# Two pre-norm blocks with attention and routed attention: GpSimd adds the key blocks of routed probabilities, the last attention layer keeps its values stationary, router and weight loads rebuilt

## The chip, the cores and the metric

The kernel runs on one Trainium2 chip, on 8 cores. Each core takes two of the 16 sequences (batches 0 and 1 below) and works alone. The time is in device microseconds, of the slowest core. A core has the engines TensorE (PE), VectorE (DVE), ScalarE (ACT), GpSimd (POOL) and SyncE (SP), each with its own queue of instructions, taken in order.

## What is computed

Everything is float32. x is 16 x 256 x 128.

```python
xn = layernorm(x)
x  = x + attention0(xn) + routed(xn)          # layer 0
xn = layernorm(x)
x  = x + attention1(xn) + units(xn)           # layer 1
# attention0: 16 heads of 64, causal softmax(q k / 8), biases on q, k, v and out
# attention1: 16 heads of 64, scores 50 * tanh(s / 50), causal softmax, no biases
# routed: p = softmax(xn @ router_w + router_b); the two largest of 4 experts are chosen per token
for e in range(4):                            # an expert has 16 heads of 8
    q, k, v = xg @ wq[e] + bq[e], xg @ wk[e] + bk[e], xg @ wv[e] + bv[e]
    att = softmax(where(token_chose_e, q @ k.T * 0.5, -1e9))
    out += p[e] * ((att @ v) @ wo[e] + bo[e]) # for the tokens that chose e
# units: h = xn @ W1 + b1;  relu(h + c * sin(theta + 0.1 h)) @ W2 + b2
```

## The kernel before

**The order is written out by hand.** `ORDER` is a list of steps `batch:kind:number`; every engine walks the same list (`for j, s in PROGRAM: run(j, s)`) and does its share of each step, or nothing. So the list sets the order of the instructions within each engine, and semaphores set what waits between engines. PSUM results pass through two rings: four banks for projections and outputs (`PROJ`), and two pairs of banks for scores (`SCORES`). `made` waits until a ring entry has been read out, `full` until it has been written.

**Steps of the start.** `Na`, `N0`: variance and normalization. `T0`: the transposes of xn, which ScalarE rounds to a high part and VectorE takes the low part of. Weights are split in the same way in the `W` steps: ScalarE makes the high part, VectorE or GpSimd (`LO_BY_POOL`) the low part, and a projection is three matmuls (`split3`). `RL`: the router's logits. `RO`: VectorE ranks the four experts of each token and writes the tables `chosen`, `barred` and `shares` (function `route`, L1020 to L1051). `RQ`, `RK`, `RW`, `SB`, `WB`: TensorE turns the tables and spreads them over the rows of the heads.

**Layer 0's attention**, per pair of heads: `Aq`, `Ak` projections for both batches, `Av` values (four per batch), `As` scores with queries on the partitions and their row maximum, `Ae` exponentials on ScalarE, the sums' reciprocal on VectorE and the scaling on GpSimd, `At` transposes, `Ao` output, written to `at` by ScalarE.

**Routed attention**, per group `g` of 4 heads: `Fp` projections (GpSimd then masks the queries for both of a token's chosen experts), `Fm` scores for the maximum, which VectorE reduces, `Fn` turning the maxima, `Fs` scores with keys on the partitions, one step for each of the two key blocks, which ScalarE exponentiates into `probs_f`, and `Fo`. In `Fo` TensorE multiplies `probs_f` first with `ones` (the sums, ring entry `Fsum`) and then with the values `vf`, in both cases once per key block and head; the four heads of a group use four column tiles of the array. VectorE takes the reciprocal of the sums and multiplies, GpSimd weighs with the router's share and adds the two slots into `y`.

**The end of layer 0.** `X1` adds up both outputs through their weights, and VectorE adds x and normalizes.

**Layer 1**, per batch and pair of heads: `Cp` projections, `Cv` values, `Cs` scores with keys on the partitions, which ScalarE passes through tanh and exp and GpSimd masks with `affine_select`, `Co` output. In `Co` (L600 to L612) the probabilities are the stationary operand and the moving one is a window of 128 columns of `v`, in which each head has 64 values and a column of ones (`DHV` = 65), so that the sum of each query stands in column 64. VectorE takes the reciprocals of four columns and multiplies into `an`. `Ct` transposes two pairs of `an`, and ScalarE copies them to `at`. `Hc`, `Hp`, `Hs`, `Hr` are the units with the sine; `X2` and `X3` sum up layer 1, `X3` with the last two pairs alone.

The lines of before that the change touches most:

```python
for of_sum in (True, False):                                     # Fo on TensorE, L681
    r = sums if of_sum else s
    for kb in range(BLKS):
        for h in range(GH):
            lhs = ones[:, 0:HROWS] if of_sum else vf[:, j, kb, c:c + HROWS]
            mm = pe.matmul(proj(j, r)[HROWS * h:HROWS * (h + 1), :], lhs,
                           probs_f[:, h, kb * SLOTS:(kb + 1) * SLOTS], start=(kb == 0), stop=(kb == 1))
```

Of the kernel before, what the change touches and what calls it, by code (L numbers as in the profile page):

```python
# [1348 lines left out]
```

## Time and profile before

| | |
|---|---|
| time of the kernel before, median of 3 runs | 257.44 us (255.9 to 257.68) |
| time of the profiled execution | 257.19 us |
| its span on the slowest core (core 2) | 255.3 us |
| spans of the eight cores | 247.3 to 255.3 us |
| busy: PE, DVE, ACT, POOL | 233.5, 179.4, 148.8, 90.5 us |
| moved by DMA over the span | 7.60 MB |

The span is the time from the first to the last instruction of one core; the time of the execution holds it and a little around it. Busy times are sums over one engine. PEclk, the granted clock, is the share of 2.4 GHz that TensorE was given; 0.50 is 1.2 GHz. In the rows, L12 is line 12 of the kernel; `out<-in` names the tensor written and those read, and x is a count of instructions. One matmul in float32 is listed as two instructions.

### The profile page before, as it was taken

Reading aid. Unit: us, or ns where it says so; the run is one execution under the profiler, and the core shown is the slowest. Engines: PE = TensorE matmul, PEld = TensorE weight load, DVE = VectorE, ACT = ScalarE, POOL = GpSimd, SP = SyncE. Lnnn points to the kernel's source line nnn. Section 1 sums busy time; section 2 is a strip of 40 time slices with the busy share of each in tenths; the row PEclk is TensorE's granted clock in tenths of the full one; section 3 lists DMA queues with packets and bytes.
Section 4 is the critical chain, followed back from the end, with each engine's and each line's share of the span. In section 5 each row is a group of like instructions: output and inputs, shape, how many; then the busy total and the mean of one; then the engine's idle time right before and its main releaser. Section 6 shows DMA issues by size and latency. Waiting matters only on the chain.

```text
span 255.3 us, 5541 instructions; the slowest of 8 cores (247.3 to 255.3 us)
## 1 busy us (share of the span) xinstructions
PE 233.5 (91%) x1962; PEld 166.9 (65%) x1962; DVE 179.4 (70%) x449; ACT 148.8 (58%) x322; POOL 90.5 (35%) x138
## 2 busy tenths in 40 slices
...
PEclk9995699999995999999999999999999999999999
...
DMA packets 5194, 7.60 MB, mean 30 GB/s; under 512 B 672, under 2 KB 3888, under 8 KB 5168
## 3 DMA queue, kind: packets, MB, share of 16 engines
...
## 4 chain that ended last, share of the span: by engine, by line
PE 75%; DVE 15%; issue 4%; ACT 3%; DMA 2%; POOL 0%; SPq 0%; DVEq 0%; ACTq 0%
PE ps L475 13%; PE ps L687 10%; PE ps L663 6%; PE ps L563 5%; PE ps L584 5%; PE ps L609 5%; PE ps L574 4%; PE ps L597 4%; PE ps L696 3%; PE ps L647 3%; DVE chosen L1043 2%; PE ps L539 2%; PE ps L611 2%; PE ps L726 2%; PE ps L705 2%
## 5 line engine op out<-in xcount | busy, mean ns | idle before, releaser
L876 ACT ACTIVATE probs_f<-ps 128x1024 f32<-128x1024 f32 x32 | 31.0, 1022 | 24.4 <-PE ps L666 24.4
L1175 DVE TENSOR_REDUCE chosen<-ps 128x4 fp32r<-128x1024 f32 x32 | 37.7, 1221 | 6.9 <-PE ps L654 6.7
L931 POOL TENSOR_SCALAR probs_a<-probs_a,over_q 128x128 f32<-128x128 f32 x64 | 27.2, 445 | 36.4 <-DVE over_q L1124 36.4
L802 ACT ACTIVATE probs_a<-probs_a,nmax_q 128x128 f32<-128x128 f32 x64 | 28.2, 446 | 3.8 <-DVE nmax_q L1117 3.8
L1183 DVE RECIPROCAL of<-ps 128x512 f32<-128x512 f32 x8 | 26.8, 3347 | 2.0 <-PE ps L687 2.0
L937 POOL TENSOR_SCALAR_AFFINE_SELECT probs_a<-probs_a 128x512 f32<-128x512 f32 x16 | 10.5, 654 | 42.7 <-ACT probs_a L846 42.7
L962 POOL TENSOR_TENSOR of<-of,w_bc 128x512 f32<-128x512 f32 x8 | 10.6, 1320 | 39.5 <-DVE of L1186 39.5
L843 ACT ACTIVATE probs_a<-ps 128x768 f32<-128x768 f32 x16 | 12.9, 809 | 17.1 <-PE ps L597 17.0
L1117 DVE CUSTOM_DVE_ANT_0 probs_a<-ps,later 128x128 f32<-128x128 f32 x64 | 18.7, 353 | 3.8 <-PE ps L563 3.8
L609 PE MATMUL ps<-v,probs_a 128*128 128x128 f32 x128 | 20.2, 280 | 0.0
L663 PE MATMUL ps<-qs,kf 32*128 32x512 f32 x128 | 18.2, 638 | 1.4 <-issue 1.3
L574 PE MATMUL ps<-ident,probs_a 128*128 128x128 f32 x96 | 14.8, 293 | 3.9 <-DVE kf L1158 3.9
L609 PEld LDWEIGHTS ps<-v,probs_a 128*128 128x128 f32 x128 | 16.8, 191 | 1.7 <-issue 1.1
L574 PEld LDWEIGHTS ps<-ident,probs_a 128*128 128x128 f32 x96 | 11.2, 148 | 7.3 <-DVE kf L1158 4.1
L687 PE MATMUL ps<-probs_f,ones 128*32 128x512 f32 x128 | 15.4, 598 | 0.0
L563 PE MATMUL ps<-qk 64*128 64x128 f32 (+1 forms) x128 | 15.2, 374 | 0.1
L687 PE MATMUL ps<-probs_f,vf 128*32 128x512 f32 x128 | 15.2, 592 | 0.0
L949 POOL TENSOR_TENSOR qs_r<-qf,sel_bc 128x512 fp32r<-128x512 f32 x8 | 10.2, 1273 | 13.6 <-ACT qf L856 13.6
L1143 DVE RECIPROCAL ra<-ps 128x4 f32<-128x4 f32 x16 | 2.9, 181 | 16.8 <-PE ps L611 16.7
L584 PE MATMUL ps<-by_key,v 128*64 128x256 f32 (+1 forms) x128 | 14.2, 349 | 0.4 <-DVE by_key L1133 0.4
L1097 DVE COPY qk<-ps 128x512 f32<-128x512 f32 x16 | 10.6, 686 | 4.7 <-PE ps L475 4.6
L846 ACT ACTIVATE probs_a<-probs_a 128x768 f32<-128x768 f32 x16 | 13.5, 845 | 0.5
...
## 6 DMA issues: line engine op xcount, KB each, us to landing
...
```

The lines of the kernel that those rows point to most:

```text
L475: mm = pe.matmul(o, a, b, start=(n == 0), stop=(n == 2))
L563: mm = pe.matmul(o[:, e, a:a + b], q[r, a:a + P], k[r, 0:b], start=True, stop=True)
L574: mm = pe.transpose(proj(j, r)[:, c], pp[:, e, c], ident)
L584: mm = pe.matmul(o[DH * e:DH * (e + 1), kb * P:SEQ], v[:, j, kb, 2 * p + e, 0:DH], kt[:, e, 0:2 * P] if kb == 0 else kt[:, e, 2 * P:3 * P] ...
L609: mm = pe.matmul(oo, pp[:, qb, e, :], v_window(j, 0, 2 * p + e), start=True, stop=(qb == 0))
L663: pe.matmul(bank[h], kf[tile[h], j, buf, c], qs[tile[h], j, buf, :], start=True, stop=False)
L687: mm = pe.matmul(proj(j, r)[HROWS * h:HROWS * (h + 1), :], lhs, probs_f[:, h, kb * SLOTS:(kb + 1) * SLOTS], start=(kb == 0), stop=(kb == 1))
L802: ins = nc.scalar.activation(pp[:, e, c], pp[:, e, c], ACT.Exp, scale=-1.0, bias=nmax_q[:, b, e, qb:qb + 1], accum_out=sums_q[:, b, e, qb: ...
L876: nc.scalar.activation(probs_f[:, 2 * n:2 * n + 2, s[2] * SLOTS:(s[2] + 1) * SLOTS], scores(j, r), ACT.Exp, scale=ROUTED_SCALE).then_inc(f ...
L931: ins = nc.gpsimd.tensor_scalar(pp[:, e, c], pp[:, e, c], over_q[:, b, e, qb:qb + 1], 1.0, ALU.mult, ALU.mult)
L1175: nc.vector.tensor_reduce(top[:, 2 * n:2 * n + 2, :, EXPERTS:AUX].rearrange("p h c o -> p h (c o)"), scores(j, r).rearrange("p a (b c) -> ...
L1183: nc.vector.reciprocal(of[:], proj(j, sums)).then_inc(freed(j, sums), 1)
```

## The change

1. **Fo.** GpSimd adds the two key blocks of `probs_f` into a new tensor `folded`, in two halves of two heads each, once the exponentials of the second key block are there. TensorE does the values first and then the sums, from `folded`, once per head.
2. **Co.** The values are the stationary operand (64 columns, two heads in two column tiles) and the probabilities, now stored by head, the moving one, so the output stands transposed, as `at` wants it. The sums come from matmuls with `ones` of 64 columns, so that each sum stands in 64 rows; for the second query block GpSimd has added its two key blocks into a fourth block of `probs_a`. VectorE takes the reciprocal of 128 x 256 sums and multiplies into `at`. `Ct`, `an`, the columns of ones and the windows are gone. `ra` lies in the tensor that held `spread`, so VectorE waits for `WB` of both batches first.
3. **Values of layer 0.** Their bias is no longer added in `Av`, but to the output in `Ao`, on ScalarE, from a column of `cols`. `Av` 1 and 3 are copied by ScalarE, 0 and 2 by VectorE.
4. **Router.** The comparisons, and the writes of `chosen`, `barred` and `shares`, cover both blocks and all four heads in one instruction each. In step `RO` GpSimd waits for the tables.
5. **Loads.** The weights lie in HBM chunk by chunk, each contiguous, and the bias rows of the values (512 KB of 768) are no longer loaded. `l1_v` is loaded into `y` early, without a wait.
6. **Order.** A new list, without `Ct`.

```diff
-0:Na 1:Na 0:N0 0:BQ 0:W:rt 1:N0 0:T0 0:W:l0_qk0 1:T0 0:W:l0_v 0:RL 0:RO 0:Aq:0 0:Ak:0 0:W:ffn_qk 0:K 0:Aq:1 0:W:ffn_v
-0:Ak:1 1:As:0 0:As:0 0:RQ 0:RK 0:Av:3 0:W:l0_qk1 0:SB 0:Fp:0 0:RW 0:As:1 1:Fv:0 0:Ae:0 1:Ae:0 0:Av:1 0:Ak:2 0:Aq:2
-0:Fm:0:0 0:WB 0:Av:0 0:Av:2 0:At:0 0:Fm:0:1 0:W:l0_qk2 1:At:0 0:W:l0_qk3 0:Fp:1 0:Ao:0 1:As:1 0:As:2 0:Ae:1 0:Fn:0
-1:Ae:1 1:Av:0 1:Av:2 0:Fv:0 0:Fs:0:0 1:Av:3 1:Av:1 1:RL 0:Fs:0:1 0:At:1 0:Fv:1 0:Ak:3 0:Fm:1:1 0:Ae:2 0:Fp:2 0:Aq:3
-1:As:2 1:Ao:0 1:Fv:1 1:At:1 0:Fm:1:0 1:Ae:2 0:Ao:1 0:At:2 1:As:3 1:Ao:1 0:As:3 0:W:ff1 0:Fn:1 1:At:2 0:Ak:5 0:Fm:2:1
-1:Ae:3 0:W:l1_v 0:Fo:0 0:Ae:3 1:RO 0:Fs:1:0 0:Aq:4 0:Ao:2 0:Fs:1:1 0:Fp:3 0:Ak:4 0:Aq:5 0:Fm:2:0 1:At:3 1:Ao:2 0:As:4
-0:At:3 1:RQ 1:As:4 0:Ae:4 0:As:5 1:Ae:4 0:Aq:6 0:Fn:2 0:Ao:3 1:Ao:3 0:Fm:3:1 0:Ak:6 0:At:4 1:At:4 1:As:5 0:As:6 0:Ak:7
-0:Ae:5 1:Ae:5 1:Ao:4 0:Ao:4 1:SB 0:Fm:3:0 0:Ae:6 0:Fo:1 0:Fs:2:0 1:Fp:0 0:Aq:7 0:At:5 0:Fs:2:1 0:Fn:3 1:At:5 1:RK
-0:As:7 1:As:6 0:Ae:7 0:Fo:2 0:Fs:3:0 0:Ao:5 0:At:6 1:Fm:0:0 1:Ao:5 1:Fp:1 0:At:7 0:Fs:3:1 0:Ao:6 1:RW 0:Ao:7 1:Fm:0:1
-0:LV 0:Fo:3 0:W:l1_qk0 1:Ae:6 1:As:7 0:W:l1_qk1 0:X1 1:Ae:7 1:Fn:0 0:W:l1_qk2 1:At:6 1:Fs:0:0 1:WB 0:T1 0:W:l1_qk3
-1:Ao:6 1:Fs:0:1 1:At:7 0:Cp:1 0:Cv:1 1:Fm:1:0 1:Fp:2 0:Cv:2 0:Cs:1 0:Cp:0 1:Fm:1:1 0:Hc 0:Cv:3 0:Cv:0 0:Cs:0 1:Fn:1
-1:Fm:2:0 1:Fo:0 1:Fs:1:0 0:Co:1 0:Cp:2 1:Fs:1:1 1:Fp:3 0:Cp:5 0:Cs:2 0:Cp:3 1:Fm:2:1 0:Co:0 0:Cs:3 1:Fn:2 1:Fm:3:1
-1:Fo:1 1:Fs:2:0 0:Ct:0 0:Co:3 1:Fs:2:1 0:Cp:4 0:Co:2 1:Fm:3:0 1:Fo:2 1:Fn:3 0:Cs:5 1:Ao:7 1:Fs:3:0 0:Ct:1 0:Cp:6
-0:Cp:7 1:Fs:3:1 0:Co:5 0:Cs:4 1:Fo:3 1:X1 0:Cs:6 0:Co:4 0:Hp:0 1:T1 0:Hp:1 0:Ct:2 0:Cs:7 0:Co:6 1:Cp:0 1:Cp:1 1:Cv:2
-1:Cv:3 1:Hp:1 1:Hp:0 1:Cv:1 1:Cs:1 1:Cs:0 1:Cv:0 1:Cp:3 1:Cp:2 0:Co:7 1:Cp:5 0:Hs 1:Co:1 1:Cs:3 1:Cs:2 1:Hr 1:Co:0
-1:Cp:4 0:Hr 1:Cp:7 1:Ct:0 1:Co:3 1:Cs:4 1:Cs:5 1:Co:2 1:Cp:6 0:Ct:3 1:Ct:1 1:Co:4 1:Co:5 1:Cs:7 1:Cs:6 1:Ct:2 0:X2
-1:Co:6 1:Co:7 1:X2 1:Ct:3 0:X3 1:X3
+0:Na 1:Na 0:N0 0:BQ 0:K 0:W:rt 1:N0 0:T0 0:W:l0_qk0 1:T0 0:RL 0:RO 0:W:ffn_qk 0:Ak:0 0:Aq:0 0:Aq:1 0:Ak:1 0:W:l0_v
+1:RL 0:RW 0:RK 0:RQ 1:As:1 0:As:1 0:SB 0:W:l0_qk1 0:Fp:0 1:As:0 1:Ae:1 1:Av:2 0:Fp:1 0:Ak:3 0:W:ffn_v 0:WB 0:Fm:0:0
+0:Ae:1 0:Av:0 1:Av:1 1:Av:3 0:Av:1 0:Fm:0:1 1:At:1 0:Av:3 0:As:0 1:Av:0 1:Ae:0 0:Fn:0 0:Fv:0 0:W:l0_qk3 0:W:l0_qk2
+0:Fm:1:0 0:At:1 0:Ae:0 1:Fv:1 0:Av:2 0:W:l1_v 0:Ak:2 1:RO 0:Fs:0:0 1:Ao:1 0:Ao:1 0:Aq:2 0:Fs:0:1 1:At:0 0:At:0 1:As:2
+0:As:2 1:RQ 0:Fp:2 0:Aq:3 0:Fm:1:1 1:Ao:0 0:Ao:0 0:As:3 1:Ae:2 1:Fv:0 0:Fn:1 0:Fv:1 0:Fm:2:1 0:Ae:2 1:SB 0:Ak:4 1:At:2
+0:Aq:4 0:Fm:2:0 0:W:ff1 0:Ae:3 0:Fo:0 0:Fs:1:0 1:Fp:0 1:Ao:2 0:Fs:1:1 1:RW 0:At:2 1:RK 1:As:4 1:As:3 0:At:3 0:Aq:5
+1:Fm:0:0 1:Ae:4 0:Ao:3 0:Ao:2 0:As:4 0:Fp:3 0:Fn:2 1:Fm:0:1 1:Ae:3 0:Fo:1 0:Ae:4 0:Fs:2:0 0:Ak:5 1:Fp:1 0:Fs:2:1
+1:At:3 0:Aq:6 1:Fn:0 0:Fm:3:1 1:Ao:3 1:At:4 0:At:4 0:Fm:3:0 0:Ak:6 1:Ao:4 0:As:5 0:As:6 0:Fn:3 1:As:5 0:Ae:5 0:Aq:7
+0:Ak:7 1:Fm:1:1 1:Ae:5 0:Ae:6 0:Fo:2 0:Fs:3:0 1:WB 0:Ao:4 0:Fs:3:1 0:At:6 0:At:5 0:As:7 1:As:6 0:Ao:5 0:Ao:6 1:At:5
+1:Fm:1:0 0:Ae:7 0:Fo:3 1:Fs:0:0 0:At:7 0:Hc 1:Fs:0:1 1:Fn:1 0:Ao:7 0:LV 1:As:7 1:Fp:2 0:X1 1:Ae:7 1:Ae:6 1:Fo:0
+1:Fs:1:0 1:Ao:5 0:W:l1_qk0 0:T1 1:Fs:1:1 1:At:7 0:Cp:0 1:Fm:2:0 1:At:6 1:Fp:3 0:Cs:0 0:Cp:1 1:Fm:2:1 0:W:l1_qk1 1:Ao:7
+1:Ao:6 0:Cs:1 1:Fn:2 1:Fm:3:1 0:W:l1_qk2 1:Fo:1 0:W:l1_qk3 1:Fs:2:0 0:Cp:5 0:Cp:2 1:Fs:2:1 0:Cv:3 0:Cv:2 0:Cv:0
+1:Fm:3:0 0:Cp:3 0:Cv:1 0:Cs:5 1:Fn:3 1:Fo:2 1:Fs:3:0 0:Co:0 0:Cp:6 1:Fs:3:1 0:Co:5 0:Co:1 0:Cs:6 0:Cs:3 0:Cp:4 0:Cs:2
+1:Fo:3 0:Co:6 0:Co:3 1:X1 0:Hp:1 0:Cp:7 0:Cs:4 1:T1 0:Co:2 0:Hp:0 0:Cs:7 1:Cv:2 1:Cp:2 1:Cp:3 1:Cp:5 1:Cp:0 1:Cv:3
+1:Hp:0 1:Hp:1 1:Cv:1 1:Cv:0 1:Cs:5 0:Co:4 0:Co:7 1:Cs:3 1:Cs:0 1:Co:5 1:Cs:2 1:Cp:6 1:Cp:7 1:Cp:4 1:Cp:1 0:Hs 1:Co:3
+1:Co:0 1:Cs:1 1:Cs:7 1:Co:2 1:Cs:4 1:Co:1 0:Hr 1:Cs:6 1:Co:7 0:X2 1:Co:4 1:Co:6 1:Hr 1:X2 0:X3 1:X3
```

TensorE, `Co` and `Fo`; waits for `Ct` in `X2` and `X3` become waits for `Co`:

```diff
                     pp = probs_a[:, PROBS.bank(j, ("Cs", p)), :, :, :]
+                    for kb in range(BLKS):
+                        for e in range(2):
+                            pe.matmul(o[DH * e:DH * (e + 1), kb * P:SEQ], v[:, j, kb, 2 * p + e, :],
+                                      pp[:, e, 0:BLKS, :] if kb == 0 else pp[:, e, BLKS, :], start=(kb == 0), stop=(kb == 1))
+
+                    pe.wait_ge(fold1_done, MASKED[j, ("Cs", p)])
                     for e in range(2):
-                        for qb in range(BLKS):
-                            oo = o[:, (2 * qb + e) * WIDE:(2 * qb + e + 1) * WIDE]
-                            mm = pe.matmul(oo, pp[:, qb, e, :], v_window(j, 0, 2 * p + e), start=True, stop=(qb == 0))
-                            if qb:
-                                mm = pe.matmul(oo, pp[:, 2, e, :], v_window(j, 1, 2 * p + e), start=False, stop=True)
-                    mm.then_inc(done, 1)
+                        mm = pe.matmul(o[DH * e:DH * (e + 1), SEQ:2 * SEQ], ones[:], pp[:, e, 0:BLKS + 2:BLKS + 1, :],
+                                       start=True, stop=True)
...
-                    for of_sum in (True, False):
-                        r = sums if of_sum else s
...
+                    for kb in range(BLKS):
+                        for h in range(GH):
+                            c = (GH * g + h) * HROWS
+                            mm = pe.matmul(o[HROWS * h:HROWS * (h + 1), :], vf[:, j, kb, c:c + HROWS],
+                                           probs_f[:, h, kb * SLOTS:(kb + 1) * SLOTS], start=(kb == 0), stop=(kb == 1))
+                    mm.then_inc(done, 1)
+                    pe.wait_ge(fold_done, 2 * FO[j, s])
+                    for h in range(GH):
+                        mm = pe.matmul(proj(j, sums)[HROWS * h:HROWS * (h + 1), :], ones[:, 0:HROWS], folded[:, h, :],
+                                       start=True, stop=True)
+                    mm.then_inc(proj_full[PROJ.bank(j, sums)], 1)
```

GpSimd (`RO`, `Cs`, `Fs`) and ScalarE (`Ao`):

```diff
+                elif kind == "RO":
+
+                    pool.wait_ge(routes_ready, ROUTED[j, ("RL",)])
...
+                    pool.wait_ge(mask_done, MASKED[j, s])
+                    nc.gpsimd.tensor_tensor(pp[:, :, BLKS + 1, :], pp[:, :, 1, :], pp[:, :, BLKS, :], ALU.add
+                                            ).then_inc(fold1_done, 1)
...
+                elif kind == "Fs" and s[2] == BLKS - 1:
+                    n = FO[j, ("Fo", s[1])]
+                    if n > 1:
+                        i, last = steps_of("Fo")[n - 2]
+                        full(pool, i, ("Fsum", last[1]))
+                    for half in range(2):
+                        read(pool, j, s + (half,))
+                        p = probs_f[:, 2 * half:2 * half + 2, :]
+                        nc.gpsimd.tensor_tensor(folded[:, 2 * half:2 * half + 2, :], p[:, :, 0:SLOTS], p[:, :, SLOTS:2 * SLOTS],
+                                                ALU.add).then_inc(fold_done, 1)
...
-                    nc.scalar.activation(at[:, j, s[1], :], proj(j, s)[:, 0:SEQ], ACT.Copy).then_inc(freed(j, s), 1)
+                    nc.scalar.activation(at[:, j, s[1], :], proj(j, s)[:, 0:SEQ], ACT.Identity, bias=column("v0", s[1])
+                                         ).then_inc(freed(j, s), 1)
```

VectorE (`route`, `Co`):

```diff
+                ranks = rank[:].rearrange("p b (o e) -> p b o e", o=1).to_broadcast([P, BLKS, GH, EXPERTS])
                 for c in range(2):
-                    mine = slice(c * BLKS, (c + 1) * BLKS)
-                    for h in range(GH):
-                        r = slice(HROWS * h, HROWS * h + EXPERTS)
-                        nc.vector.tensor_scalar(chosen[:, j, mine, r], rank[:], float(c), -1.0, ALU.is_equal, ALU.mult)
...
+                    to = chosen[:, j, c * BLKS:(c + 1) * BLKS, :].rearrange("p b (h r) -> p b h r", h=GH)[:, :, :, 0:EXPERTS]
+                    nc.vector.tensor_scalar(to, ranks, float(c), -1.0, ALU.is_equal, ALU.mult)
...
+                    for i in range(BATCH):
+                        full(dve, i, ("WB",))
+                    link(nc.vector.reciprocal(ra, proj(j, s)[:, SEQ:2 * SEQ]))
+                    nc.vector.tensor_tensor(at[:, j, s[1], :], proj(j, s)[:, 0:SEQ], ra, ALU.mult).then_inc(freed(j, s), 1)
```

Loads:

```diff
-            "l0_v": ("l", columns(2048, 3072), w_l0, probs_raw[:, 2048:3072]),
+            "l0_v": ("l", columns(2048, 3072), w_l0_v, probs_raw[:, 2048:3072]),
...
-            load("bias_v", y[:].rearrange("p j g c -> p (j g c)")[:, 0:1536], bias_v)
             load_chunk("ffn_v")
+            load("bias_vf", b_vf, bias_vf)
```

## Rows read from the trace of the kernel before

**Rows 1.** The page: busy time and share, and the clock in 40 slices

```profile
PE 233.5 (91%) x1962; PEld 166.9 (65%) x1962; DVE 179.4 (70%) x449; ACT 148.8 (58%) x322; POOL 90.5 (35%) x138
...
PEclk9995699999995999999999999999999999999999
```

**Rows 2.** Cores: span, mean granted clock of TensorE

```profile
core 0: 247.3 us, clock 0.993
...
core 2: 255.3 us, clock 0.966
```

**Rows 3.** Windows of core 2: length; PE, PEld, DVE, ACT, POOL busy; PEclk, DMA share, GB/s

```profile
16.00:20.00 4.00, 1.29 (x16) 0.91 (x13) 3.97 (x11) 0.63 (x1) 3.37 (x3) 0.91 0.81 287
20.00:32.00 12.00, 12.00 (x56) 8.55 (x57) 7.59 (x33) 7.70 (x24) 4.88 (x8) 0.60 0.01 5
73.40:77.90 4.50, 0.62 (x8) 0.34 (x4) 4.47 (x18) 1.44 (x3) 2.98 (x4) 0.93 0.02 4
77.90:86.00 8.10, 8.10 (x47) 5.87 (x48) 5.24 (x19) 2.79 (x10) 0.00 (x0) 0.61 0.00 1
```

**Rows 4.** Window of core 0, the same columns

```profile
16.00:32.00 16.00, 14.57 (x116) 10.94 (x118) 15.13 (x57) 12.30 (x36) 10.83 (x16) 1.00 0.19 67
```

**Rows 5.** Windows of core 2: between the X1 steps, and behind them

```profile
133.40:202.10 68.70, 66.38 (x608) 43.37 (x608) 45.19 (x69) 35.26 (x50) 20.32 (x25) 1.00 0.01 1
202.10:255.30 53.20, 48.96 (x418) 45.59 (x418) 27.17 (x80) 31.51 (x46) 8.05 (x12) 1.00 0.06 21
```

**Rows 6.** Chain that ended last: start us, us, what

```profile
183.81 0.80 PE ps L584 x8
...
192.10 3.57 PE ps L687 x32
...
202.05 0.85 PE ps L597 x8
...
233.07 0.87 PE ps L619 x8
...
243.18 0.45 PE ps L609 x4
...
245.19 0.45 PE ps L609 x4
```

**Rows 7.** VectorE by form: busy us, mean ns, idle before and releaser

```profile
L1183 DVE RECIPROCAL of<-ps 128x512 f32<-128x512 f32 x8 | 26.8, 3347 | 2.0 <-PE ps L687 2.0
...
L1145 DVE TENSOR_TENSOR an<-ps,ra 128x128 f32<-128x128 f32 x32 | 7.8, 286 | 0.6
...
L1143 DVE RECIPROCAL ra<-ps 128x4 f32<-128x4 f32 x16 | 2.9, 181 | 16.8 <-PE ps L611 16.7
...
L1190 DVE TENSOR_TENSOR x<-ps,x 128x256 f32<-128x256 f32 x2 | 0.8, 425 | 6.0 <-PE ps L705 6.0
```

**Rows 8.** Timeline of VectorE and GpSimd: start us, us, instruction

```profile
10.21 2.38 POOL L921 TENSOR_TENSOR w_l_lo<-probs_f,w_l_hi 128x1024 fp32r<-128x1024 f32 x1 [3.19 <-ACT w_l_hi L755]
...
10.48 2.13 DVE L1077 TENSOR_TENSOR lg<-lg,r 128x8 f32<-128x8 f32 x1
...
73.40 3.01 DVE L1043 TENSOR_SCALAR chosen<-rank 128x8 fp32r<-128x8 f32 x4
...
76.39 0.38 DVE L1043 TENSOR_SCALAR chosen<-rank 128x8 fp32r<-128x8 f32 x4
...
207.40 0.69 DVE L1216 TENSOR_TENSOR probs_f<-probs_f,y 128x512 f32<-128x512 f32 x1
...
209.45 0.64 POOL L937 TENSOR_SCALAR_AFFINE_SELECT probs_a<-probs_a 128x512 f32<-128x512 f32 x1 [3.23 <-ACT probs_a L846]
...
209.58 1.05 DVE L1216 TENSOR_TENSOR probs_f<-probs_f,y 128x512 f32<-128x512 f32 x1
```

**Rows 9.** Groups by line: GpSimd's add, ScalarE's exponential

```profile
L876 ACT ACTIVATE probs_f<-ps 128x1024 f32<-128x1024 f32 x32 | 31.0, 1022 | 24.4 <-PE ps L666 24.4
...
L964 POOL TENSOR_TENSOR y<-of 128x256 f32<-128x256 f32 x8 | 6.3, 788 | 0.6
```

More of the change, by code:

```diff
@@ L71 @@
 _at = 0
-for _name, _width in (("qk0", 2 * PAIRS), ("qkf", 2 * GROUPS), ("router", BLKS * EXPERTS), ("ff", 4 * FBLK)):
+for _name, _width in (("qk0", 2 * PAIRS), ("qkf", 2 * GROUPS), ("router", BLKS * EXPERTS), ("ff", 4 * FBLK),
+                      ("v0", PAIRS)):
     COLS[_name] = (_at, _width)
@@ L325, in blocks @@
         loaded = {n: sem("loaded_" + n) for n in (
-            "x0", "x1", "spread", "col", "rt", "ffn_qk", "ffn_v", "l0_v", "bias_v", "rows", "b_o", "wout0", "wo", "wout1",
+            "x0", "x1", "spread", "col", "rt", "ffn_qk", "ffn_v", "l0_v", "bias_vf", "rows", "b_o", "wout0", "wo", "wout1",
             "wff2", "ff1", "l1_v", *(f"l{l}_qk{n}" for l in (0, 1) for n in range(4)))}
@@ L425, in load_chunk @@
             def load_chunk(name):
-                _, part, src, dst = CHUNKS[name]
-                load(name, dst, part(src))
+                _, _, src, dst = CHUNKS[name]
+                load(name, dst, src)
             for j in range(BATCH):
@@ L442, in _ @@
                 load(name, dst, src)
+            load_chunk("l1_v")
             for j, s in PROGRAM:
-                if s == ("W", "l1_v"):
-                    for i in range(BATCH):
-                        for n in range(4):
-                            read(sp, i, ("Av", n))
-                    load_chunk("l1_v")
-                elif s == ("LV",):
+                if s == ("LV",):
                     for key in last_of([(0, ("Ao", p)) for p in range(PAIRS)]):
@@ L722, in run @@
                                       stop=False)
-                    made(j, *[("Ct", m) for m in range(PAIRS // 2 - 1)])
+                    made(j, *[("Co", m) for m in range(PAIRS - 2)])
                     for m in range(PAIRS - 2):
@@ L754, in run @@
                             full(act, i, product)
-                    nc.scalar.activation(part(W[w][0]), raw, ACT.Copy).then_inc(w_hi, 1)
+                    hi = part(W[w][0])
+                    nc.scalar.activation(hi, like(raw, hi), ACT.Copy).then_inc(w_hi, 1)
                 elif kind == "K":
@@ L920, in run @@
                     pool.wait_ge(w_hi, SPLIT[j, s])
[L921 to L925 removed]
+                    nc.gpsimd.tensor_tensor(lo, like(raw, hi), hi, ALU.subtract).then_inc(w_lo[1], 1)
                 elif kind == "Ae":
@@ L959, in run @@
                         for i in range(BATCH):
-                            for value in [("Av", n) for n in range(4)] + [("Fv", 0), ("Fv", 1)]:
-                                read(pool, i, value)
+                            for b in range(BLKS):
+                                read(pool, i, ("Fv", b))
                     nc.gpsimd.tensor_tensor(of[:], of[:], w_bc[:, j, :], ALU.mult).then_inc(weighed, 1)
```

167 lines of the change are left out of this document (60 added, 107 removed).

## The prediction, on record before the change was timed

> **What bounds the kernel now.** I read the page first. TensorE is busy for 233.5 of 255.3 us and VectorE for 179.4, GpSimd for 90.5; the clock row shows two dips, in the 4th and 5th of its 40 slices and in the 13th [rows 1]. So the span is the matrix work plus some 22 us in which TensorE has nothing, and whatever the dips add. Next the cores: the profiled core 2 is the slowest, 255.3 us at a mean granted clock of 0.966, while core 0 runs the same program in 247.3 us at 0.993 [rows 2]. The two lose time in different places, so I went to windows. On core 2 TensorE works for 1.29 us between 16 and 20 us, and for the 12 us after that its granted clock is 0.60 of full, that is mostly the lower level, 1.2 GHz. The same again at 73.4 to 77.9 us (0.62 us of work in 4.5) and then 8.1 us at 0.61 [rows 3]. Core 0 has 14.6 us of work from 16 to 32 us and keeps 2.4 GHz, a granted clock of 1.00 [rows 4]. Both gaps stand where VectorE builds the routing tables (RO of batch 0 and of batch 1), and there the timeline shows what VectorE is doing: the 8-element subtraction L1077 takes 2.13 us, from 10.48 to 12.61 us, and GpSimd's L921 runs from 10.21 to 12.59. Four 8-element writes of L1043 take 3.01 us at 73.4 us, and the next four 0.38 us [rows 8]. The router is short work that stands still behind GpSimd.
>
> The Trainium skill, "SBUF — State Buffer", section "Who interferes with whom", says that VectorE and GpSimd share a pair of ports, held for a whole instruction, which a VectorE instruction takes when it has two SBUF inputs or runs in a two-port mode. By that rule the end at 12.61 just after 12.59 is a lock released, and the trace agrees.
>
> **The sum**, made against the profiled execution: span 255.3 us, time 257.2 us, which is 0.2 us under the median of the runs (257.4).
>
> *Routed sums, Fo (8 steps).* A Fo now is sixteen matmuls in four rounds of four that run side by side, 3.57 us [rows 6]. Adding the two key blocks first takes away one round of four: 3.57 / 4 = 0.89 us. 8 x 0.89 = **7.1 us less** on TensorE, all in stretches where it is the chain.
>
> *Last layer, Co and Ct.* Three halves of a Co lie between the starts 243.18 and 245.19, so a Co is 1.34 us. The new value part has the shape of Ao, 0.80 us for 256 + 128 columns; the sums are 256 columns more, some 0.45 us. Together 1.25: 16 x 0.09 = 1.4 us less. The eight Ct go; two of them are 0.87 us, so 3.5 us less [rows 6]. **4.9 us less** on TensorE. ScalarE loses eight copies, which hides.
>
> *What VectorE pays for it.* The reciprocal was of 4 elements (181 ns) and becomes one of 256. At 512 elements it takes 3347 ns, so 1.7 us. The two products (2 x 286 ns) become one of 256 from PSUM, like L1190's 425 ns [rows 7]. A Co costs 2.1 us in place of 0.75: 1.35 more, 16 times, 22 us. Five of these Co stand between the two X1 steps, where VectorE is busy 45.2 of 68.7 us and has room. Eleven stand behind 1:X1, where it is busy 27.2 of 53.2 [rows 5]; that becomes 27 + 15 = 42 us against TensorE's 49 - 3 = 46. VectorE stays under TensorE, but its Co now follow each other at 2.1 us where TensorE needs 1.25 us for one, so the last stage will not keep its 3 us gain. I charge **3 us more**. Bounds: 0, if all hides, and 15 (11 x 1.35), if none does.
>
> *Router.* Batch 0 first: no GpSimd splitting stands ahead of it any more, and in the new order GpSimd waits in RO until the tables are there. L1077 falls from 2.13 us to some 0.2; eight writes of L1043 and four of L1048 become three instructions, each like one of the undisturbed 0.1 us ones, perhaps 0.2 [rows 8]. The tables should be ready 4 to 6 us earlier, sooner than TensorE has finished the first four projections. The gap of 2.7 us goes, and with it the low clock: 12 x 0.40 = 4.8 us [rows 3]. That is 7.5 at most; nothing at least, as core 0 has no low clock to lose. I take **5 less**. What is late next are the split weights (ffn_qk, l0_v), which GpSimd now begins only after RO.
> Batch 1: its RO moves forward, behind 0:Ak:2, and shrinks likewise; the gap of 3.9 us and 8.1 x 0.39 = 3.2 us of clock come to 7.1 [rows 3]. I take **6 less**. The bound below is zero, if another wait stands in its place.
>
> *GpSimd.* Each group's two folds are 1024 elements each from two SBUF inputs, as in L921's 2.38 us: 4.8 us x 8 = 38. The sixteen adds of Cs have 256 elements, as L964's 0.79 us: 12.6 [rows 8, 9]. GpSimd rises from 90.5 to some 141 us: room in the sum. On the path is the time from the last score matmul of a group to its sums: two exponentials of 1.02 us, of which the first precedes a fold, then 4.8 us of folds, about 5.8; the value matmuls cover 1.8 of it. In the new order TensorE has 9 to 14 us of other steps before most Fo, 6.0 before 0:Fo:3, and 5.6 and 5.8 before 1:Fo:2 and 1:Fo:3 (the latter two Co, three Cs of 0.85 us and one Cp [rows 6]). The adds and selects of Cs stand in GpSimd's queue there. I charge **1.5 more**, for those two; bounds 0 and 8 x 3.5 = 28 (below).
>
> *At nothing:* two of four Av copies per batch go to ScalarE (148.8 us busy before [rows 1], with the copies of Ct gone); the value bias rides on the at copy. Contiguous loads and 512 KB of bias rows fewer: the first loads, x and l0_qk0, are ahead of that anyway. The reordering: the steps are the same but for Ct, only two Fs, two Fm and a Fp move ahead of 0:X1, so nothing but the waits counted above can come from it. If that cover fails, it is the slack of VectorE: 179.4 + 22 less some 10 for router and Av, some 190 us in a shorter span, over 80%.
>
> Sum: -7.1 - 4.9 + 3 - 5 - 6 + 1.5 = -18.5; 257.2 - 18.5 = 238.7. The slowest core decides, and the low clock may vanish on all at once; I say **238 us**.
>
> **Rivals.**
> 1. *VectorE bounds the last stage.* For it: 42 us of work, none of which may start before 1:X1, each Co with two chained instructions, and the sine part of Hs (queued ahead of 1:Co:3) holds all Co behind it. Against: TensorE's own sum is higher, and the new order puts 0:X2 ahead of the last two Co. It costs up to the 15 of the bound less the 3 charged; half way, 8: **246 us**.
> 2. *The lock is moved, not removed.* GpSimd reads SBUF for 50 us more. A 0.64 us select, begun just before, lengthened L1216 from 0.69 to 1.05 us [rows 8]. VectorE's two-input instructions outside the router are nine weight splits, four L1216 and eight L1222. If 14 of them meet a fold and wait half of it, 1.2 us, that is 17 us of VectorE, perhaps half of it on the path: **246 us**. That is what the page's rule on the shared pair would make of this change; that VectorE's reads of PSUM stay free of it speaks against a large sum.
> 3. *The gaps come back elsewhere.* TensorE waits at the start for the later-split weights, or behind VectorE for batch 1, and the clock drops as before: the 11 us of the router are not won: **249 us**.
> 4. *Slower: folds queue on GpSimd.* Place: the wait for the folded sums in each Fo, behind which every later matmul stands. GpSimd takes its steps in order, so a fold can stand behind an Fp, an Ae, or the select and add of a Cs (0.64 + 0.79 us). From 2.4 us more per group on, the change is slower than before (8 x 2.4 = 19); at 3.5 us it is 28: 238.7 + 28 = **266 us**. Against: leads of 9 to 14 us in five of the eight groups, GpSimd busy 60% of the time.
>
> **How the numbers follow.** Forecast 0.55, rival 1 0.14, rival 2 0.07, rival 3 0.10, rival 4 0.11, and 0.03 for mixtures that end near no change. The first four are faster by over 1% (what a measurement of this kernel can tell from no change), save the worst end of rivals 1 and 3, where the costs add up to 255: faster 0.83, same 0.06, slower 0.11. The forecast alone reaches from 230 (all the router's 14.6, no charge for VectorE or folds: 257.2 - 12 - 14.6) to 245. For 8 in 10 I take in rivals 1 to 3: **229 to 251 us**.
>
> **What would show it.** Right: sums of Fo on TensorE at 0.9 us per group, a Co of some 1.25 us and no Ct; L1077's successor at 0.2 us; clock 1.00 after 20 us and no TensorE gap over 2 us at either RO; VectorE 185 to 195 us, GpSimd 135 to 145. Wrong: TensorE waits on GpSimd's folds for over 5 us in all; behind 1:X1 a span of 53 us or more with TensorE waiting on the reciprocal; a clock below 0.97 on the slowest core.

## The result and the profile after

The changed kernel takes 238.76 us, median of 4 runs (238.43 to 239.11), the kernel before 257.17 us (4 runs as well); the ratio is 0.930, 95% interval 0.926 to 0.934. That is 18.4 us less, where 238 us was forecast (range 229 to 251). Beside it on another chip it took 238.78 us (ratio 0.929, 0.925 to 0.932). Medians are over all runs of a kernel, ratios over its fast runs alone; e1 and e10 have one slow run each, which moves the median by 0.1 us at most.

The page of the changed kernel, its busy times, then TensorE, VectorE and the clock in 40 slices:

```profile
PE 214.7 (91%) x1866; PEld 148.1 (62%) x1866; DVE 199.1 (84%) x399; ACT 147.9 (62%) x318; POOL 139.7 (59%) x169
...
PE   0697999999999999999799799999999899998995
...
DVE  5669789689978969878998989974979798999992
...
PEclk9997999999999999999999999999999999999999
```

TensorE is as full as before (91%), and VectorE is now at 84% of the span where it was at 70% [rows 1]: 199.1 us of work, above the 185 to 195 that the prediction named as a sign of being right. The clock has one dip left, in the 4th slice.

The cores of the changed kernel, the first and the slowest:

```profile
core 0: 235.1 us, clock 0.993
...
core 7: 237.1 us, clock 0.991
```

Of before they lay 8 us apart [rows 2]; now all eight lie between 235.1 and 237.1 us. Core 0, which had lost least before, went from 247.3 to 235.1 us, and the core that had been slowest went from 255.3 to 235.1.

The chain of the changed kernel, an Fo (values L665, folded sums L670), and two Co (values L594, sums L599):

```profile
173.57 1.85 PE ps L665 x16
175.43 0.86 PE ps L670 x8
...
225.54 0.80 PE ps L594 x8
226.34 0.43 PE ps L599 x4
226.78 0.65 PE ps L594 x8
```

Fo is 2.71 us where it was 3.57, and a Co 1.23 us, or 1.08 right behind another, where it was 1.34 [rows 6]. VectorE and GpSimd by form (busy us, mean ns):

```profile
L1126 DVE RECIPROCAL early<-ps 128x256 f32<-128x256 f32 x16 | 28.1, 1754 | 0.9
...
L1127 DVE TENSOR_TENSOR at<-ps,early 128x256 f32<-128x256 f32 x16 | 6.8, 424 | 0.6
```

```profile
L943 POOL TENSOR_TENSOR folded<-probs_f 128x1024 f32<-128x1024 f32 x16 | 37.6, 2372 | 2.5 <-ACT probs_f L856 2.5
...
L921 POOL TENSOR_TENSOR probs_a<-probs_a 128x256 f32<-128x256 f32 x16 | 11.7, 734 | 1.3
```

The reciprocal takes 1754 ns and its product 424, 2.18 us per Co; a fold takes 2372 ns.

The stages show where the time went. The table gives for core 0 of each kernel, in us, when the first of the `wo` matmuls in 0:X1 and the last in 1:X1 started, and the span. The middle stage lies between the two, the last behind them. The rows from e4 on are the experiments of the next section.

| kernel | 0:X1 | 1:X1 | span | middle | last |
|---|---|---|---|---|---|
| before | 122.8 | 193.7 | 247.3 | 70.9 | 53.6 |
| changed | 123.1 | 182.7 | 235.1 | 59.6 | 52.4 |
| e4, old order | 120.9 | 194.0 | 253.2 | 73.1 | 59.2 |
| e5, old order, sums unfolded | 119.1 | 192.3 | 252.8 | 73.2 | 60.5 |
| e9, old order, short reciprocal | 122.2 | 196.1 | 247.4 | 73.9 | 51.3 |
| e12, router alone on before | 116.7 | 187.7 | 241.2 | 71.0 | 53.5 |
| e1, sums unfolded | 127.3 | 189.9 | 242.2 | 62.6 | 52.3 |
| e3, short reciprocal | 123.6 | 183.2 | 233.9 | 59.6 | 50.7 |
| e7, constants early | 122.9 | 181.6 | 234.0 | 58.7 | 52.4 |

On core 0 nearly all of the gain lies in the middle stage. That holds for part of the time only: the middle stage is 11.3 us shorter on every one of the eight cores (70.9 to 71.0 us before, 59.6 to 59.7 now), but the `wo` matmuls of 0:X1 started between 122.8 us (core 0) and 130.8 (core 2) before and start between 123.1 and 125.1 now. The slowest core of each run gained 5.7 us ahead of them, 11.4 in the middle and 1.1 in the last stage.

### The profile page after: what moved, and what is told of

It reads as the page before. It is cut to its first block, busy times and chain, and to the rows that moved or that the text cites. A ratio compares the mean times of both kernels' runs of the same rounds, so it can differ in the third digit from the quotient of the medians.

```text
span 237.1 us, 5308 instructions; the slowest of 8 cores (235.1 to 237.1 us)
## 1 busy us (share of the span) xinstructions
PE 214.7 (91%) x1866; PEld 148.1 (62%) x1866; DVE 199.1 (84%) x399; ACT 147.9 (62%) x318; POOL 139.7 (59%) x169
## 4 chain that ended last, share of the span: by engine, by line
PE 70%; DVE 16%; issue 5%; ACT 4%; DMA 2%; ACTq 0%; POOL 0%; DVEq 0%
PE ps L462 12%; PE ps L526 6%; PE ps L644 5%; PE ps L665 5%; PE ps L550 5%; PE ps L571 4%; PE ps L561 4%; PE ps L594 3%; PE ps L628 3%; DVE early L1126 3%; DVE of L1161 3%; PE ps L584 3%; PE ps L670 3%; DMA early<-in_consts 2%; PE ps L708 2%
## 5 line engine op out<-in xcount | busy, mean ns | idle before, releaser
L856 ACT ACTIVATE probs_f<-ps 128x1024 f32<-128x1024 f32 x32 | 31.0, 1021 | 18.4 <-PE ps L647 18.4
L943 POOL TENSOR_TENSOR folded<-probs_f 128x1024 f32<-128x1024 f32 x16 | 37.6, 2372 | 2.5 <-ACT probs_f L856 2.5
L1126 DVE RECIPROCAL early<-ps 128x256 f32<-128x256 f32 x16 | 28.1, 1754 | 0.9
L917 POOL TENSOR_SCALAR_AFFINE_SELECT probs_a<-probs_a 128x512 f32<-128x512 f32 x16 | 11.2, 700 | 21.1 <-ACT probs_a L826 20.6
L665 PE MATMUL ps<-probs_f,vf 128*32 128x512 f32 x128 | 15.4, 598 | 0.0
L594 PE MATMUL ps<-probs_a,v 128*64 128x256 f32 (+1 forms) x128 | 13.7, 334 | 0.8 <-POOL probs_a L917 0.8
L584 PE MATMUL ps<-qk 64*128 64x256 f32 (+1 forms) x128 | 14.0, 344 | 0.4 <-ACT probs_a L823 0.4
L561 PE MATMUL ps<-ident,probs_a 128*128 128x128 f32 x96 | 13.4, 279 | 0.7 <-DVE of L1161 0.3
L584 PEld LDWEIGHTS ps<-qk 64*128 64x128 f32 x128 | 10.8, 186 | 4.9 <-issue 2.3
L561 PEld LDWEIGHTS ps<-ident,probs_a 128*128 128x128 f32 x96 | 10.4, 140 | 5.2 <-issue 2.4
L647 PE MATMUL ps<-max_r,bar_r 5*128 5x512 f32 x64 | 13.2, 791 | 0.0
L571 PE MATMUL ps<-by_key,v 128*64 128x256 f32 (+1 forms) x128 | 12.8, 334 | 0.0
```

Source lines behind the costliest of these rows:

```text
L561: mm = pe.transpose(proj(j, r)[:, c], pp[:, e, c], ident)
L584: mm = pe.matmul(oo[:, e, :], kq[r, SEQ + kb * P:SEQ + (kb + 1) * P], kq[r, kb * P:SEQ], start=True, stop=True)
L665: mm = pe.matmul(o[HROWS * h:HROWS * (h + 1), :], vf[:, j, kb, c:c + HROWS], probs_f[:, h, kb * SLOTS:(kb + 1) * SLOTS], start=(kb == 0), ...
L856: nc.scalar.activation(probs_f[:, 2 * n:2 * n + 2, s[2] * SLOTS:(s[2] + 1) * SLOTS], scores(j, r), ACT.Exp, scale=ROUTED_SCALE).then_inc(f ...
L943: nc.gpsimd.tensor_tensor(folded[:, 2 * half:2 * half + 2, :], p[:, :, 0:SLOTS], p[:, :, SLOTS:2 * SLOTS], ALU.add).then_inc(fold_done, 1)
L1126: link(nc.vector.reciprocal(ra, proj(j, s)[:, SEQ:2 * SEQ]))
```

## The experiments

**What the folds are worth (e1).** GpSimd's folds of the routed groups are taken out, TensorE sums both key blocks:

```diff
-                    pe.wait_ge(fold_done, 2 * FO[j, s])
-                    for h in range(GH):
-                        mm = pe.matmul(proj(j, sums)[...], ones[:, 0:HROWS], folded[:, h, :], ...)
+                    for kb in range(BLKS):
+                        for h in range(GH):
+                            mm = pe.matmul(proj(j, sums)[...], ones[:, 0:HROWS],
+                                           probs_f[:, h, kb * SLOTS:(kb + 1) * SLOTS], ...)
```

> The changed kernel with the folds of the routed groups undone: GpSimd adds nothing there, TensorE makes the sums of Fo from both key blocks. Theory (TensorE's work sets the time, the folds hide): eight rounds of 0.86 us come back, 238.8 + 6.9 less the at most 1.5 us of waits on folds: 244 to 246 us. Rival (the folds cost VectorE and the queue of GpSimd nearly what they save, by the port that both share): 238 to 241 us. If the folds had been a loss it would be under 238.

Measured: 244.85 us (ratio 0.951, 0.948 to 0.954), as the theory says. The folds are worth some 6 us where TensorE saves 6.9. The trace of the changed kernel shows no wait of TensorE on a fold: before L670 it stood only for 16 short issue gaps, 4.8 us of the weight queue in all. What the folds cost is on VectorE, which is busy for 199.1 us with them and 193.3 without. Timeline of the changed kernel, in step Hc, whose instructions have 4 elements:

```profile
117.08 1.28 POOL L955 TENSOR_TENSOR of<-of,w_bc 128x512 f32<-128x512 f32 x1 [2.68 <-DVE of L1164]
117.38 1.00 DVE L1219 TENSOR_SCALAR tmp<-col 128x4 f32<-128x4 f32 x1
...
119.14 4.68 POOL L943 TENSOR_TENSOR folded<-probs_f 128x1024 f32<-128x1024 f32 x2
...
119.23 4.60 DVE L1223 SCALAR_TENSOR_TENSOR tmp<-tmp 128x4 f32<-128x4 f32 x2
...
123.77 1.26 POOL L932 TENSOR_TENSOR qs_r<-qf,sel_bc 128x512 fp32r<-128x512 f32 x1
123.87 1.20 DVE L1226 TENSOR_SCALAR th<-tmp 128x4 f32<-128x4 f32 x1
```

The same instructions with the folds out (L1213 and L1216 there):

```profile
122.23 0.36 DVE L1213 SCALAR_TENSOR_TENSOR tmp<-tmp 128x4 f32<-128x4 f32 x2
122.63 0.17 DVE L1216 TENSOR_SCALAR th<-tmp 128x4 f32<-128x4 f32 x1
```

Two instructions take 4.60 us and end at 123.83 us, when the fold ends at 123.82; without folds 0.36. The next (L1226) ends at 125.07, GpSimd's L932 at 125.03. Hc's ten instructions took VectorE from 117.38 to 126.76 us, 9.4 us.

**Is GpSimd's wait in RO needed (e2)?**

```diff
-                elif kind == "RO":
-                    pool.wait_ge(routes_ready, ROUTED[j, ("RL",)])
```

> The changed kernel without GpSimd's wait for the routing tables in RO; nothing else differs. Theory (router work of VectorE stands still behind a GpSimd instruction that reads SBUF): at the start GpSimd has nothing to run before the first RO anyway, since the split of ffn_qk comes about when the tables are being written; VectorE's small instructions of an RO take over 2 us more in at least one of the two batches, and the time is 239 to 243 us. Rival (the merging of the instructions alone does it, the wait is empty): 238 to 239.5 us, and RO as short as in the changed kernel.

Measured: 238.46 us (0.927, 0.924 to 0.929). The time is the rival's, but RO is not as short as the rival said. VectorE and GpSimd in RO of batch 0 without the wait, from the timeline:

```profile
11.91 2.41 POOL L901 TENSOR_TENSOR w_ffn_lo<-at,w_ffn_hi 128x1024 fp32r<-128x1024 f32 x1 [4.89 <-ACT w_ffn_hi L738]
...
12.07 2.30 DVE L1022 TENSOR_TENSOR less<-less,same 128x32 f32<-128x32 f32 x1
```

The same instruction with the wait:

```profile
12.47 0.19 DVE L1025 TENSOR_TENSOR less<-less,same 128x32 f32<-128x32 f32 x1
```

So the wait does keep the router from being caught, 2.1 us in batch 0, as the theory said; in batch 1 RO is equally short in both. But the 2.1 us do not reach the time, where the theory had 239 to 243 us. On the slowest core of either kernel TensorE's longest wait behind the start is the same one, `one_r` from ScalarE, 1.5 us with the hold and 1.3 without; what makes it is shown below.

**What the reciprocals cost (e3).** The outputs of layer 1 are scaled by 16 sums only, which the product (not shown) spreads over its columns.

```diff
-                    link(nc.vector.reciprocal(ra, proj(j, s)[:, SEQ:2 * SEQ]))
+                    link(nc.vector.reciprocal(ra[:, 0:16], proj(j, s)[:, SEQ:SEQ + 16]))
```

> The changed kernel with the reciprocal of Co taken of 16 columns instead of 256 and spread over the product, so layer 1's outputs are scaled by other queries' sums; all else as it was. It takes some 1.5 us from each of the 16 Co on VectorE, 24 us in all. Theory (VectorE stays under TensorE, part of the last stage follows it): 233 to 236 us, the stage behind 1:X1 3 to 5 us shorter. Rival (VectorE bounds the last stage): 223 to 228 us, that stage 11 x 1.5 = 16 us shorter less what TensorE has of its own. Rival (all of it hides): 238 to 239 us.

Measured: 236.91 us (0.920, 0.916 to 0.923), with

```profile
L1126 DVE RECIPROCAL early<-ps 128x16 f32<-128x16 f32 x16 | 4.1, 255 | 11.5 <-PE ps L599 11.1
```

24 us of VectorE's work are gone, 11 x 1.5 of them in the last stage, and the time is 1.9 us shorter, the last stage 1.7 (52.4 to 50.7 us). That lies just above the theory's 233 to 236 us, the stage gained less than its 3 to 5, and both are far from VectorE as the bound.

**The order (e4).** The changed kernel with the old ORDER, the eight Ct taken out.

> The changed kernel with the order of the kernel before, the Ct steps taken out. Theory of the prediction (the order moves waits, no work): the TensorE gain of 12 us stays, but the split of l0_v and ffn_qk stands ahead of RO or in it again and the folds have no lead of other steps before 0:Fo:3, 1:Fo:2 and 1:Fo:3: 242 to 250 us. Rival (the order is worth nothing): 238 to 240 us. Rival (without the new order the folds' wait eats the change): 255 us or more.

Measured: 257.96 us (1.004, 1.001 to 1.006). All of the gain is gone. Windows of its slowest core, middle and last stage (length; PE, PEld, DVE, ACT, POOL busy; clock, DMA), and what TensorE waited for (total us, times, longest):

```profile
122.70:195.90 73.20, 65.00 (x587) 40.94 (x586) 54.92 (x71) 36.55 (x56) 46.52 (x44) 1.00 0.00 1
195.90:256.20 60.30, 48.52 (x397) 38.41 (x395) 44.10 (x69) 28.49 (x40) 15.63 (x22) 0.94 0.06 19
```

```profile
PE ps L671 <- POOL folded L944: 6.9, 4, 2.5
PE ps L645 <- issue: 2.9, 7, 0.9
PE ps L595 <- DVE at L1128: 2.7, 1, 2.7
```

In the middle stage TensorE works for 65.0 of 73.2 us, in the last for 48.5 of 60.3 at a clock of 0.94. It waits on folds for 6.9 us, which is too little for 19. The 242 to 250 us of my theory fell. The rival that named the number blames the waits on folds, and these are only part of it. The router's part is kept here: on cores 0, 2 and 3 TensorE works throughout from 16 to 32 us at a granted clock of 1.00.

**The old order, unfolded (e5).** Both edits, e4 and e1.

> The old order again, everything else as in the changed kernel, but with the sums of Fo made by TensorE from both key blocks. In the old order the changed kernel takes 258.0 us, with TensorE waiting at the folded sums (6.9 us idle there). Theory (in the old order the folds are the loss: nothing stands between the last scores and Fo in four of the eight groups): unfolding takes 6.9 us of work back but frees the waits and what they delay, 249 to 254 us. Rival (the folds are still worth their 7 us and the old order loses elsewhere, in the router and in Co): 262 to 266 us. Rival (even): 256 to 260 us.

Measured: 255.54 us (0.994, 0.991 to 0.996). In the old order the folds are a loss, but of 2.4 us: TensorE's 7 us of work come back, and what goes with the folds is some 9 us. The larger part of the 19 us is not there. All three expectations missed the number; the direction was the theory's.

**The old order, short reciprocal (e9).** Both edits, e4 and e3; layer 1's outputs are scaled by 16 sums.

> The changed kernel in the old order without Ct (258.0 us), with the reciprocal of Co taken of 16 columns instead of 256 and spread, so layer 1's outputs are scaled wrongly. In the old order the stage behind 1:X1 lasts 60 us against 52.5 in the new one and 53.5 in the kernel before. Theory (in the old order VectorE's reciprocals bound the last stage, and part of the stage ahead): 246 to 250 us, last stage 50 to 53 us. Rival (the last stage is longer by its waits on GpSimd's add and on the ring): 255 to 257 us, last stage 58 us or more.

Measured: 249.15 us (0.969, 0.964 to 0.974). The last stage falls from 59.2 to 51.3 us on core 0, as the theory says; the middle stage does not move. So the same reciprocals cost 8.8 us in the old order and 1.9 in the new one.

**The router alone (e12).** The kernel before, with the new `route` and GpSimd held in RO; all else as before.

> The kernel before with the new router alone: merged comparisons and writes, and GpSimd held in RO. Order, Fo, Co and loads as before. Theory of the prediction (both gaps of TensorE and the low clock behind them come from RO): 11 us less on the slowest core, 7 at least: 246 to 250 us, clock 0.99 or more on all cores, the first stage (to 0:X1) 118 to 121 us on all. Rival (other waits take their place): 253 to 257 us.

Measured: 244.43 us (0.952, 0.948 to 0.955), 12.7 us less, more than expected. TensorE's waits of 2.7 us for `shares` and of 3.9 us for `kf`, on the slowest core before, are gone and down to 0.6 us. Spans, then windows of its slowest core, then VectorE's timeline:

```profile
core 2: 242.2 us, clock 0.999
...
core 4: 242.9 us, clock 1.000
```

```profile
16.00:20.00 4.00, 4.00 (x28) 2.75 (x28) 3.51 (x20) 2.49 (x6) 3.77 (x3) 1.00 0.73 275
20.00:32.00 12.00, 12.00 (x102) 9.17 (x103) 10.51 (x23) 9.80 (x30) 8.72 (x13) 1.00 0.03 10
60.00:70.00 10.00, 8.91 (x79) 5.42 (x73) 9.72 (x19) 7.37 (x12) 6.99 (x11) 1.00 0.01 2
```

```profile
11.00 0.17 DVE L1074 TENSOR_TENSOR lg<-lg,r 128x8 f32<-128x8 f32 x1
...
12.65 1.95 DVE L1026 TENSOR_TENSOR pr<-ex,r 128x8 f32<-128x8 f32 x1
...
15.64 0.27 DVE L1042 TENSOR_SCALAR chosen<-rank 128x32 fp32r<-128x32 f32 x2
```

TensorE works throughout from 16 to 32 us, at 2.4 GHz (1.00), where before it had 1.29 of 4 us and then 0.60; about batch 1's RO it works for 8.91 of 10 us, where it had 0.62 of 4.5 [rows 3]. L1077's successor L1074 takes 0.17 us, two writes of `chosen` 0.27; L1026 is still caught once, 1.95 us, behind a GpSimd instruction that began before RO. The first stage ends at 116.7 us on core 0 and 117.7 on core 2, which had 122.8 and 130.8. The middle stage is as long as before (71.0 us). Merging and holding were not tried apart on this kernel.

**Room on GpSimd (e10).** Each fold is done twice.

```diff
+                        nc.gpsimd.tensor_tensor(folded[...], p[:, :, 0:SLOTS], p[:, :, SLOTS:2 * SLOTS], ALU.add
+                                                ).then_inc(fold_done, 1)
+                        pool.wait_ge(fold_done, 4 * (n - 1) + 2 * half + 1)
```

> The changed kernel with each of the 16 folds of the routed groups done twice on GpSimd, into the same place: 38 us more on GpSimd (177 of about 240 us). In the changed kernel TensorE waited nowhere for a fold. Theory (the lead of the new order was sized to the folds, 5.6 to 14 us against 5.8, so doubling uses it up): TensorE now waits before the folded sums, 3 us or more per group in several groups, and the time is 250 to 265 us. Rival (there is slack in the queue of GpSimd): 239 to 244 us.

Measured: 272.87 us (1.059, 1.053 to 1.065), 34 us more than the changed kernel for 38 us more of GpSimd. Its page and TensorE's wait:

```profile
PE 236.1 (87%) x1866; PEld 160.2 (59%) x1866; DVE 193.9 (72%) x399; ACT 148.4 (55%) x318; POOL 177.3 (65%) x185
```

```profile
PE ps L670 <- POOL folded L946: 12.4, 5, 3.4
```

TensorE stands 12.4 us at the folded sums, and the mean clock falls to 0.90 on this core, where the same matmuls take 236.1 us in place of 214.7. GpSimd is busy for only 65% of that span: its share of time says nothing on how near the edge a fold in front of TensorE stands.

**The constants of the sine units moved (e7).** e6 is the changed kernel beside it.

```diff
-...0:Ae:7 0:Fo:3 1:Fs:0:0 0:At:7 0:Hc 1:Fs:0:1 ...
+...0:RL 0:RO 0:Hc 0:W:ffn_qk ...
+                elif kind == "Hc":                       # GpSimd
+                    pool.wait_ge(turn_ready, 1)
```

> The changed kernel itself, beside the next two, on the same chip: 238 to 239.5 us.

> The changed kernel with Hc, the eleven dependent 4-column instructions for the sine units, moved from between 0:At:7 and 1:Fs:0:1 to right behind the first RO, and GpSimd held there until they are done. In the changed kernel they took 9.4 us of VectorE (117.4 to 126.8 us) behind GpSimd's folds, against some 2 us with the folds undone. Theory (VectorE is close enough to the bound for 7 us of standing still to show): 1 to 4 us less, 235 to 238 us. Rival (TensorE had work enough there): within 0.7 us of the changed kernel. Rival (the 2 us more at the start cost as much): no gain, and a gap of TensorE before 20 us that is longer.

Measured: e6 238.78 us (0.929, 0.925 to 0.932), e7 236.13 us (0.919, 0.915 to 0.923): 2.65 us less, and the fastest kernel of this study. The two instructions of the timeline above are now

```profile
14.09 0.36 DVE L1225 SCALAR_TENSOR_TENSOR tmp<-tmp 128x4 f32<-128x4 f32 x2
14.48 0.17 DVE L1228 TENSOR_SCALAR th<-tmp 128x4 f32<-128x4 f32 x1
```

and all cores keep a mean clock of 1.00. On core 0 the span is 1.1 us shorter, 0.9 of it in the middle stage. On the slowest core it goes from 237.1 to 234.4 us; there the low clock behind 20 us is gone as well, so the 2.65 us are not the price of Hc alone. Whether Hc's place or the hold on GpSimd took the low clock away was not tried apart.

**The logits of batch 1 moved too (e8).** 1:RL goes behind the first RO, and GpSimd waits there for its exponential.

> As the one before, and 1:RL moved ahead as well, behind the first RO, with GpSimd held until its exponential is done. In the changed kernel VectorE's L1065 of 1:RL took 2.33 us behind GpSimd's splitting of l0_v, and TensorE stood for 1.55 us before its matmul at 19.86 us with the clock at 0.66 in the next 4 us. Theory (that lock makes the gap and the low clock): 1.5 to 3 us less than the kernel before it in this list, clock 1.00 from 20 us on in all cores. Rival (holding GpSimd delays the split weights as much): the same or up to 2 us more.

Measured: 236.99 us (0.922, 0.918 to 0.925), 0.9 us more than e7: the rival, if by intervals that overlap. The lock itself is gone (the subtraction takes 0.17 us, and TensorE works for 4.00 of the 4 us from 16 to 20 on the slowest core, where it had 3.15 in e7), and the time is no shorter for it. The low clock was gone already.

**GpSimd's add in Co (e11).** e7, with the sums of Co made by TensorE from both key blocks and without GpSimd's add.

> The kernel with Hc moved forward (236.1 us), and in Co the sums made by TensorE from both key blocks, without GpSimd's add of 256 elements: TensorE has 128 columns more per Co, 16 x 0.22 = 3.6 us, GpSimd 11.7 us less. Theory (TensorE's work sets the time here too): 238.5 to 240 us. Rival (the adds lengthen the way from the exponential to Co and lock VectorE's port in the last stage, where VectorE is the fuller engine): 233 to 236 us.

Measured: 238.22 us (0.927, 0.924 to 0.930), 2.1 us more than e7 for 3.6 us of TensorE's work. The adds pay, by a little less than my lower end said. The two were timed on different chips.

## Why the prediction was right, and where it was not

**The number** came out at 238.8 for 238. It did so with one step wrong, which the number does not show, since the change came with its order, and partly by luck: of the 18.4 us, TensorE's work is 13.1 less (12.0 forecast), the reciprocals cost 1.9 (3), the waits on folds nothing (1.5). That leaves 7.2 us for the router and all the rest, where I had 11 for the router alone. The two sides, each nearly 4 us off, cancel. This is an estimate, as not all of TensorE's work comes back as time.

*TensorE's work, 12.0 us less: right.* On core 0 it fell from 227.5 to 214.4 us, 13.1. Fo gave 0.86 per group (0.89 forecast). e1 gives some 6 us for the folds of 7.1. Co at 1.23 us and the missing Ct were read in the trace, not undone alone.

*VectorE's reciprocals, +3: right in kind, and 1.9 by e3.* The last stage had 44.0 us of VectorE's work in 52.1 (42 forecast):

```profile
16.00:20.00 4.00, 2.45 (x24) 1.96 (x23) 3.93 (x12) 1.23 (x4) 3.04 (x2) 1.00 0.66 239
20.00:24.00 4.00, 4.00 (x18) 2.78 (x19) 3.52 (x19) 3.59 (x12) 2.08 (x2) 0.66 0.00 2
185.00:237.10 52.10, 46.34 (x400) 37.46 (x399) 44.01 (x70) 28.27 (x40) 15.68 (x22) 0.99 0.07 22
```

*Waits on folds, +1.5: not there.* TensorE waited for none. The cost that was there, small VectorE instructions caught by the shared port, stood as the second rival: it took 7.6 us of VectorE in Hc and, by e7, at most 2.65 us of the time, low clock included (1.1 on core 0), where the rival had 8. The rival had not listed Hc, and the forecast's list of what moves ahead of 0:X1 leaves it out, with two Fn and WB: in the new order Hc stands right behind 1:Fs:0:0 and 0:At:7, among the folds. With Hc away VectorE's work is 190.0 us (e7), as forecast. The Trainium skill, "SBUF — State Buffer", section "Who interferes with whom", says that the second instruction to come waits until the first is done. In the rows above the trace agrees: the ends lie 0.01 to 0.04 us apart.

*The router, -11: more, 12.7 alone,* and by the mechanism named, as e12's windows show. In the changed kernel itself part of it did not come, and the third rival is right for that part: the first stage ends at 123.1 us on core 0, in e12 at 116.7, though some of that is the routed steps that now stand ahead of it. TensorE still has a gap at the start (2.45 of 4 us busy, then a clock of 0.66, in the window above). The timeline of the changed kernel shows why:

```profile
10.87 0.17 DVE L1065 TENSOR_TENSOR lg<-lg,r 128x8 f32<-128x8 f32 x1
...
12.91 0.27 DVE L1033 TENSOR_SCALAR chosen<-rank 128x32 fp32r<-128x32 f32 x2
...
16.34 2.35 POOL L904 TENSOR_TENSOR w_l_lo<-probs_f,w_l_hi 128x1024 fp32r<-128x1024 f32 x1 [0.44 <-ACT w_l_hi L738]
16.38 2.33 DVE L1065 TENSOR_TENSOR lg<-lg,r 128x8 f32<-128x8 f32 x1
```

Batch 0's router is clear of GpSimd (0.17 us, and 0.27 for two writes), but in the new order the logits of batch 1 come early and L1065 is caught by the split of l0_v, 2.33 us. ScalarE waits 2.48 us for it before its exponential and so comes late to `one_r` (RQ), for which TensorE stands 1.55 us.

*The reordering at nothing: wrong, and it is the step that failed.* I argued that an order moves no work, so nothing but the waits that I had counted could come from it. The sum stood all the same, because the charges for VectorE and the folds had been worked out for the new order. In the old order the same operations take 258.0 us. The parts, each alone: before 257.2; with the router 244.4; with the other parts too, in the old order, 258.0; in the new order 238.8. So the other parts, Fo and Co above all, which take 12 us of work from TensorE, lose 13.6 us where they are put into the old order: 25.6 us of waits, if all of the 12 would have come back as time. On core 0 the 12.0 us between e12 and e4 lie in all three stages (4.2, 2.1 and 5.7 us). Taken out one at a time, e9 gives 8.8 of them to the reciprocals, which stand there before TensorE in the last stage; e5 gives some 9.4 to the folds (TensorE's 7 us and the 2.4 us of loss). The other 7.4 us are open, and so is how the two act together; loads, values on ScalarE and GpSimd's adds in Co, which e4 has and e12 has not, were not tried apart. I had the row for it: the forecast says that the slack of VectorE is the cover, and that five Co lie in the middle stage and eleven in the last. What it did not do is ask what the same additions would do without the new order.

*The slower rival* (folds in front of TensorE) has its mechanism: e10, with 4.8 us more per group on GpSimd, is 34 us slower, where the rival had 28 for 3.5 us per group. The changed kernel stands less than 4.8 us of GpSimd's work per group away from it.
